# Two stacked attention layers, 16 images: 14 of the 15 unrolled passes over an image rolled into a hardware loop

**Profiler page.** How to read it: one execution, slowest core, us unless ns; L and a number is a source line. 1 busy time by engine, 2 the same in 40 slices (tenths; PEclk the granted TensorE clock), 3 DMA queues, 4 the chain that set the end, 5 groups by cost and what they waited for, 6 DMA issues and landing times.

```text
span 2878.4 us, 41175 instructions
## 1 busy us (share of the span) xinstructions
PE 2739.9 (95%) x15460; PEld 2269.5 (79%) x15460; DVE 2011.6 (70%) x3128; ACT 1811.6 (63%) x3147; POOL 1463.0 (51%) x825
## 2 busy tenths in 40 slices
PE   6899999999999999999999999999999999999978
PEld 4678878788787888878787787887878888787867
DVE  3786776767667586776867768676676866758653
ACT  3775765756667575665757657566675756657553
POOL 2654545545455454554545445454554545545442
PEclk8999999999999999999999999999999999999999
DMA  3220212102121021211202122021210212112000
GB/s 93 50 56 23 63 41 69 42 15 56 41 70 41 23 58 32 70 41 38 59 22 63 41 61 50 15 56 41 70 41 16 56 41 70 41 31 59 15 30 15
DMA packets 45814, 130.59 MB, mean 45 GB/s; under 512 B 8752, under 2 KB 10800, under 8 KB 45616
## 3 DMA queue, kind: packets, MB, share of 16 engines
q1 hardware_dynamic: 45616, 127.96, 17.3%
HBM read 35.66 MB, written 16.78 MB: 18 GB/s over the span
## 4 chain that ended last, share of the span: by engine, by line
PE 74%; DVE 10%; ACT 4%; DMA 4%; POOL 4%; issue 2%; SPq 1%; DVEq 0%; ACTq 0%
PE ring L474 41%; PE acc L474 13%; PE tbank L622 11%; PE acc L656 5%; PE acc L654 5%; DVE pt_lo L851 4%; POOL probs L1012 4%; DMA q_st<-o_f 2%; DVE negmax L954 2%; DMA k_ll<-k_ll 2%; DVE k_ll L854 1%; ACT k_hh L693 1%; ACT pt_hi L693 1%; SPq L389 1%; DVE o_f L941 1%
## 5 line engine op out<-in xcount | busy, mean ns | idle before, releaser
L1012 POOL TENSOR_TENSOR probs<-probs,rden 128x1024 f32<-128x1024 f32 x640 | 1214.1, 1905 | 1200.0 <-DVE rden L960 1200.0
L693 ACT ACTIVATE pt_hi<-tbank 128x512 fp32r<-128x512 f32 x1280 | 698.0, 596 | 565.6 <-PE tbank L622 556.1
L851 DVE TENSOR_TENSOR pt_lo<-tbank,pt_hi 128x512 fp32r<-128x512 f32 x1280 | 820.3, 682 | 259.6 <-ACT pt_hi L693 254.9
L954 DVE TENSOR_REDUCE negmax<-ring 128x1 f32<-128x1024 f32 x640 | 777.7, 1215 | 147.8 <-PE ring L474 145.2
L701 ACT ACTIVATE probs<-ring,negmax 128x1024 f32<-128x1024 f32 x640 | 717.6, 1121 | 142.7 <-DVE negmax L954 138.2
L622 PEld LDWEIGHTS tbank<-ident_word,probs_word 128*128 128x128 f32 x5120 | 505.0, 140 | 183.6 <-DVE pt_lo L851 84.2
L622 PE MATMUL tbank<-ident_word,probs_word 128*128 128x128 f32 x5120 | 539.0, 245 | 60.7 <-DVE pt_lo L851 46.3
L474 PE MATMUL ring<-k_hh,q_st 128*128 128x512 f32 x1024 | 432.6, 422 | 15.0 <-DMA q_st<-o_f 8.7
L474 PE MATMUL ring<-k_ll,q_st 128*128 128x512 f32 x1024 | 403.4, 394 | 0.0
L656 PE MATMUL acc<-pt_lo,v_st 128*128 128x512 f32 x1024 | 401.6, 392 | 0.0
L654 PE MATMUL acc<-pt_hi,v_st 128*128 128x512 f32 x1024 | 400.9, 392 | 0.0
(11 more groups left out here) (105 smaller groups left out, 3536.0 us busy)
## 6 DMA issues: line engine op xcount, KB each, us to landing
k_hh<-k_hh SPq DMA_DIRECT2D x96, 256.0 KB, 2.9
k_ll<-k_ll SPq DMA_DIRECT2D x96, 256.0 KB, 4.3
resid<-in_x_dram SPq DMA_DIRECT2D x32, 512.0 KB, 4.8
out_dram<-resid SPq DMA_DIRECT2D x64, 256.0 KB, 2.2
x_stage<-in_x_dram SPq DMA_DIRECT2D x31, 512.0 KB, 3.7
q_st<-q_st SPq DMA_DIRECT2D x32, 256.0 KB, 4.0
q_st<-o_f SPq DMA_DIRECT2D x32, 256.0 KB, 4.7
q_st<-x_stage SPq DMA_DIRECT2D x32, 256.0 KB, 3.3
```

Source lines behind the costliest of these rows:

```text
L693: return nc.scalar.activation(dst, src, ACT.Identity, **kw)
L851: return nc.vector.tensor_tensor(dst, src, hi.bitcast(F32), ALU.subtract)
L954: nc.vector.tensor_reduce(negmax[:, b:b + 1], ring[at.ring_buffer(tile)][:, :], axis=AX.X, op=ALU.max, negate=True).then_inc(max_done, 1)
L1012: pool.tensor_tensor(probs[:, b, :], probs[:, b, :], rden[:, b:b + 1].to_broadcast([P, HW]), ALU.mult).then_inc(norm_done, 1)
```

**Timings so far.**

| measure | value |
|---|---|
| median time of 3 runs | 2880.95 us (2880.54 to 2882.98) |
| profiled execution, its time / its span | 2880.54 us / 2878.4 us |
| mean granted clock of TensorE | 0.989 of full speed |
| instructions in the profile | 41175 |
| TensorE matmuls busy | 2739.9 us, 95% of the span |
| TensorE weight loads busy (beside the matmuls) | 2269.5 us, 79% |
| VectorE / ScalarE / GpSimd busy | 2011.6 / 1811.6 / 1463.0 us (70 / 63 / 51%) |
| chain that ended last | PE 74%, DVE 10%, ACT 4%, DMA 4%, POOL 4%, issue 2%, SPq 1% |

**Reference program.**

```python
# layer 0: 4 heads of 64, tokens are the 1024 positions
xt = x.reshape(B, C, H * W).transpose(0, 2, 1)
q, k, v = jnp.split((xt @ Wp.T + bp).reshape(B, -1, 4, 192), 3, axis=-1)
attn = jax.nn.softmax(jnp.einsum('bihd,bjhd->bijh', q, k) * 64 ** -0.5, axis=2)
res = jnp.einsum('bijh,bjhd->bihd', attn, v).reshape(B, -1, 256)
x = (res @ Wo.T + bo + xt).transpose(0, 2, 1).reshape(B, C, H, W)
# layer 1: group norm over 8 groups, then one head of 256
h = group_norm(x, norm_w, norm_b)
q, k, v = jnp.split(jnp.einsum('oc,bchw->bohw', qkv_w, h), 3, axis=1)   # then to tokens
attn = jax.nn.softmax(jnp.einsum('bnc,bcm->bnm', q, k) * 256 ** -0.5, axis=-1)
out = jnp.einsum('bnm,bmc->bnc', attn, v)                               # then to channels
return x + jnp.einsum('oc,bchw->bohw', proj_w, out) + proj_b[None, :, None, None]
```

**Change tried.** On each of the five engines, bodies 0 to 13 become one body inside a hardware loop whose counter n is a register; body 14, which skips the loads of a next image, stays written out behind the loop. Inside the loop, the targets of waits are expressions of n (`self.n * len(o[BODY]) + len(o[PRO])` plus a constant), as are the image numbers in the DMA addresses. Operations, their order on each engine, buffers and semaphores stay as they were. The two edits of the condition keep apart the loop's body (n is no Python integer there) and the body written out.

```diff
@@ class At, of @@
         order = ORDER[name][self.kind]
-        if self.kind == BODY and isinstance(self.n, int) and self.n == LOOPS - 1:
+        if self.kind == BODY and isinstance(self.n, int):
             order = [k for k in order if k not in NEXT_X]
         return self.base(name) + order.index(key) + 1
@@ final_pass @@
-            return kind == BODY and isinstance(n, int) and n == LOOPS - 1
+            return kind == BODY and isinstance(n, int)
@@ whole @@
         def whole(engine, part):
 
             part(engine, PRO, 0)
-            for n in range(LOOPS):
+            with engine.Fori(0, LOOPS - 1) as n:
                 part(engine, BODY, n)
+            part(engine, BODY, LOOPS - 1)
             part(engine, LAST, B - 1)
```

**Estimate beforehand.** TensorE was taken to bound the middle of the kernel. The 2881 us before, plus 46 us for 14 jumps and 8 us for register arithmetic, gave 2935 us, with a range of 2895 to 3010.

**After the run.** The kernel now needs 0.8% more time.

The changed kernel takes 2907.65 us (median of 4 runs, 2907.07 to 2912.09), the kernel before 2881.89 us beside it (2880.54 to 2882.98). The ratio is 1.008, with a 95% interval of 1.006 to 1.010: 25.8 us slower.

A forecast was written before the change was run, and what follows sets the result against it.

The forecast's parts named there:

- the two costs in the sum: Jumps at the seams between images, 46 us for 14, and register arithmetic ahead of waits, 8 us.
- TensorE pays for its jump at once: At each jump TensorE waits for an instruction fetch, priced like a small DRAM load at 2.1 us.
- the jump's term of 3.3 us a body: Stops of TensorE, ScalarE and VectorE at each jump together cost 3.3 us an image, 46 us for 14.
- ScalarE and VectorE pay again, part of it under TensorE's pause: Both jump a little later and wait for fetches; part returns to TensorE through two transposed tiles, within 3.3 us an image.
- the small load: A small load from DRAM, 2.1 us from issue to landing, taken as nearest price of an unprefetched instruction fetch.
- Register arithmetic, 8 us: Arithmetic ahead of image-dependent waits falls mostly into idle time but lengthens tight hand-overs: 8 us, with a tail upwards.
- The rival: Sequencers run ahead, hiding jumps under queued matmuls, and arithmetic is hidden too: 2881 us; chance 0.09 for within 0.2%.

**Why the direction was right and the size was wrong.**

The change made the kernel 25.8 us slower (0.8%); 54 us were forecast, with 2895 us as the lower end of the range, so the time of 2907.65 us fell inside the range and the amount was more than twice too large. That it fell inside is partly luck: the two costs in the sum came to 10.5 us together, which gives about 2892 us, and the rest came from TensorE's clock, which had no term.

**Main cause.** ScalarE and VectorE, not TensorE, bring most of the loss: with only these two in the hardware loop the kernel took 17.6 us more than before; with only TensorE in it, 6.6 us more. Inside a body the direct cost is 0.75 us (174.25 to 175.0 us at full clock), 10.5 us over 14 bodies. It is half register arithmetic (0.39 us: what remains when the loop has two turns of seven written-out bodies) and half the stops behind the jumps (the other 0.36 us). The rest of the loss is TensorE's clock: 12 stretches of 3.4 us at half clock in the bodies instead of 6, each worth about 1.6 us, 9.6 us in the profiled pair. In the timed runs the share is larger. The four runs behind the median of 2907.65 us had a mean granted clock of 0.982 to 0.984; against the 0.989 of the profiled execution before, 0.006 of 2900 us is an estimate of 17 us, and with the 10.5 us that makes 28 where 25.8 were measured. Over all 14 runs of the changed kernel the clock is 0.985 and the median 2904.2 us, 22.3 us more than before; 0.004 of 2900 us is 12 us, which makes 22 with the 10.5. These are rough: a clock is known to 0.001, which is 3 us, and it is a mean over the whole execution, the prologue included, whose clock alone was 0.90 in the trace before and 0.96 in the one after.

**"TensorE pays for its jump at once": wrong.** This is the step that failed, and with it the jump's term of 3.3 us a body: it measured 0.36. TensorE's branch does take 3.3 to 3.9 us, more than the 2.1 us that stood in the sum. But its sequencer reaches the branch while 17 pairs of weight load and matmul are still queued, at each of the 13 jumps, and the last of them starts 3.7 us behind the branch (at one seam: branch at 476.3, last queued matmul at 480.0, the new body's first transpose at 480.45). Only at the longest branches, 3.76 us and more, is the first transpose late, by up to 0.2 us. So the jump is hidden, but with nothing to spare. With TensorE alone in the loop a body was only 0.10 us longer. A body holds 964 matmuls; the about 1,030 in the prediction are those of a window of 187 us, longer than a body, and nothing hangs on the difference.

**"ScalarE and VectorE pay again, part of it under TensorE's pause": half right.** They stop, 1.6 to 1.7 us each per seam on "issue", and TensorE sees the stop through the two tile buffers. But the stop falls where TensorE has a projection of twelve matmuls and a tile of scores ahead, so 1.6 us becomes about 0.4. For the jumps 46 us were in the sum and about 5 were there. The stop itself was not sized too large (2.1 us were taken from the small load, and ScalarE stands 2.3 to 2.7 us behind its branch, VectorE 2.7 to 3.2); what was far too small was the slack that covers it, though TensorE's timeline before the change shows the work in question, twelve matmuls and four more right behind the seam's transposes, without a gap.

The Trainium skill, "Runtime: NRT & Kernel Launch", section "Instruction fetch mechanics", says that a taken branch out of the buffered pages waits for a fetch. By the stops of 1.94 and 2.01 us the trace agrees; GpSimd and SyncE, with 104 and 53 instructions in a body, went on 0.2 us after their jumps. That the stop is a fetch is inferred, as the profile names no cause for "issue". The instruction queues bear it out in part. With TensorE alone in the loop only q8 grew (2.02 to 2.52 MB), with ScalarE and VectorE alone only q14 (0.61 to 1.37 MB). But the added register instructions are fetched too: of the 1.2 MB that the full loop adds, the kernel with two turns of seven bodies, which jumps once, already has 0.6.

**Register arithmetic, 8 us: about right.** 5.5 us by the kernel with the arithmetic and nearly no jumps. Single operations take 32 to 63 ns, and TensorE, ScalarE and VectorE do 156, 151 and 187 a body, over 5 us on each; as a body grew by 0.39 us, most fall into idle time.

**The clock was left out of the sum.** In every body of both kernels TensorE pauses 0.91 us and soon after 1.82 us, waiting for pt_lo in the middle of the body, and in some bodies a stretch at half clock begins behind these pauses. The kernel before:

```profile
216.26 0.97 PE L622 MATMUL tbank<-ident_word,probs_word 128*128 128x128 f32 x6 [1.82 <-DVE pt_lo L851]
```

The changed kernel, where matmuls of 0.39 us go to 0.63 us after it:

```profile
214.22 1.34 PE L622 MATMUL tbank<-ident_word,probs_word 128*128 128x128 f32 x8 [1.81 <-DVE pt_lo L851]
215.37 0.76 PE L474 MATMUL ring<-chan_hi,a_hi 128*128 128x512 f32 x1
215.92 0.63 PE L474 MATMUL ring<-chan_lo,a_hi 128*128 128x512 f32 x1
```

The pause is the same, and only sometimes followed by half clock. The number of bodies that it hits differs between the lengths tried, and not in one direction: bodies of 174.25 us had 6 such stretches, written-out bodies padded to 175.1 us had 9, written-out bodies padded to 177.7 us had 4 (3 of them at this place). The changed kernel's 175.0 us had 11 at this place. By these single traces, a body's length accounts for 3 of the six added stretches without any loop in play. The loop also opens a second place, behind its seam's pauses: 1 of 12 in the changed kernel, 6 of 15 when its bodies were padded to 177.7 us, none in any trace where ScalarE and VectorE have no jump in every body. Counts come from one trace each and vary between runs, so the split of the clock's share into length and seam stays open, and so does what decides which bodies are hit. What is shown is that stretches are added in a written-out kernel too, and that some begin behind the seam's pauses where the loop is on ScalarE and VectorE.

**The rival.** That each jump hides under queued work, and the arithmetic too (2881 us), held nearly for TensorE's jump. It did not hold for the two engines that feed TensorE, nor for the arithmetic, which costs 5.5 us.

**What to carry to other kernels.**

Price a loop's seam engine by engine: TensorE's jump was nearly free here because 3.7 us of matmuls were queued ahead of a branch of 3.3 to 3.9 us, while an engine that feeds it just in time shows its stop, less whatever work TensorE has before it needs the result. Count the register operations that targets in the loop need as tens of nanoseconds each, and expect most of them in idle time. Where TensorE is near 95% busy, look also at the granted clock of each pass of a loop: here the rolled kernel had 12 stretches at half clock instead of 6, and a written-out one padded by 0.85 us a pass had 9, and they cost about as much as the change itself.

**What the runs showed of the hardware.**

- TensorE's taken branch shows as 3.3 to 3.9 us on its queue. On ScalarE and VectorE it shows as 40 to 63 ns, and the stop appears behind it, until the next instruction (2.3 to 2.7 and 2.7 to 3.2 us), and as "issue" of up to 2.0 us before an operation. ScalarE does one operation of the new body and stops again.
- GpSimd and SyncE, with 104 and 53 instructions a body, went on 0.2 us after a taken branch.
- A loop does not save instruction traffic here: 3.84 MB against 2.63 MB written out, with 7695 more instructions executed.
- At the branch, TensorE's sequencer was 17 pairs of weight load and matmul, 3.7 us, ahead of the array.
- The same pauses of 0.91 and 1.82 us were followed by 3.4 us at half clock in 3 to 11 of 15 bodies, in traces of kernels with bodies of different length.
